# Nine instead of ten tables looked up by one-hot matmuls in a recommendation tower

## The chip, the cores and the metric

The kernel runs on one core of one Trainium2 chip. The metric is device time in microseconds (us) of one execution, smaller is better. The engines are TensorE (PE; its weight loads are listed apart as PEld), VectorE (DVE), ScalarE (ACT), GpSimd (POOL) and SyncE (SP), which work side by side and are held together by semaphores.

## What is computed

512 samples each name one row in each of 27 embedding tables. Every row has 128 numbers; the tables have 1,000 to 125,000 rows, and twelve of them (features 2, 3, 10, 11, 12, 14, 15, 17, 20, 21, 25, 26) have exactly 1,000. For every sample the 27 rows are multiplied with each other pairwise (351 dot products), and a small dense tower follows:

```python
e = jnp.stack([tbl_0[ids[:, 0]], ..., tbl_26[ids[:, 26]]], axis=1)   # 512 x 27 x 128
z = concatenate([bottom, pairs(einsum('bfd,bgd->bfg', e, e))], axis=1)  # 512 x (128 + 351)
h = concatenate([z, bottom], axis=1)                                   # 512 x 607
h = maximum(h @ W_top1 + b_top1, 0)                                    # 512
h = maximum(h @ W_top2 + b_top2, 0)                                    # 256
y = h @ W_top3                                                         # 512 x 1
```

All is float32.

## The kernel before

The 512 samples are four chunks of 128. The rows `e` are brought into the tile `ET`, with the 128 numbers of a row along the partitions, in two ways.

**Lookup by one-hot matmuls.** `plan_tables` (lines 46 to 63) takes `N_ONE_HOT` of the twelve smallest tables, and among all such choices the first one that leaves the other tables in the fewest runs of neighbours (a run has at most four). For each chosen table n, SP loads the whole table (`tbl`, 500 KB) and the ids, spread over all partitions (`ids_b`, 128 KB), lines 240 to 251; five tables are held at a time, so from the sixth on a load waits until DVE and ACT are done with the table five earlier. A table is eight blocks of 125 rows. ACT rounds the table (`high`, line 330) and makes one or two of the eight one-hot blocks, alternately from table to table (`ACT_BLOCKS`, lines 341 and 346); DVE makes the other seven or six (line 432) and the remainder of the rounding (`low`, line 429). PE then runs 16 matmuls of 512 columns per table (line 520), for all four chunks at once, and ACT moves the result into `ET` (line 351). Two lookup banks are used in turn: lookup n waits until ACT has moved lookup n-2. ACT's order by hand is: round table n+1, its one-hot blocks, move lookup n-1.

**Gathers.** All other tables are gathered by POOL, chunk after chunk, one indirect DMA of 128 rows for each table and chunk (line 286), into `rows`. The tables of one run are transposed by PE together (`transpose_run`, line 488) into one of two banks, and moved to `ET` by DVE (runs with an even number) or ACT (odd), line 299. The gathers are in the order of the chunks and features; those of the third and fourth chunk wait until the transposes two chunks earlier have read the buffer. The transposes of the first chunk stand between the lookups on PE (one run behind each of lookups 1 to 6), the others between the matmuls of the chunk before.

**Chunks.** When all lookups are moved (`lookup_moved`), PE begins with the first chunk: pair products (`gram_unit`, line 565, two units of 32 matmuls; in the last chunk four of 16), which DVE and ACT move to `Z` (line 320); then DMAs of SP pack `Z` into full tiles (line 228 and, for the rest, line 234; for the last chunk two of them are POOL's), and the dense layers follow (lines 541 and 497; the sum at the end is DVE's, line 448). The order on each engine is written out by hand; on PE the dense layers of chunk c-1 stand between the pair products of chunk c. In the loop, the last two runs of the last chunk are transposed after the third chunk's dense layer 1 (line 621). SP loads the weights after the last table (lines 252 to 259).

With ten one-hot tables the planner takes features 2, 3, 10, 11, 12, 14, 15, 20, 21 and 26. Seventeen tables are left, in six runs: [0, 1], [4 to 7], [8, 9], [13], [16 to 19], [22 to 25]. The last chunk's last run is cut in two, [22, 23, 24] and [25].

Of the kernel before, what the change touches and what calls it, by code (L numbers as in the profile page):

```python
# [14 lines left out]
P = 128  # L15
QUAD = 32
PER_GRAM = P // QUAD
N_ONE_HOT = 10
WARM_UP = (20, 14)
TABLE_RING = 5  # L20
TABLE_K = 8
# [24 lines left out]
def plan_tables(vocab):  # L46

    least = min(vocab)
    small = [f for f in range(len(vocab)) if vocab[f] == least and least % TABLE_K == 0 and least < ONE_HOT_ROWS]

    def runs_without(one_hot):
        runs = []
        for f in range(len(vocab)):
            if f in one_hot:
                continue
            if runs and runs[-1][-1] == f - 1 and len(runs[-1]) < 4:
                runs[-1].append(f)
            else:
                runs.append([f])
        return runs  # L60

    one_hot = min(combinations(small, N_ONE_HOT), key=lambda fs: len(runs_without(fs)))
    return one_hot, runs_without(one_hot)


def dlrm_tower_kernel(nc, bottom_t, ids, ids_t, tables, w1_ab, w1_tiles, w2, b2, w3, out):
# [25 lines left out]
    one_hot, all_runs = plan_tables([t.shape[0] for t in tables])  # L92
    act_blocks = [ACT_BLOCKS[n % 2] for n in range(N_ONE_HOT)]
    ACT_HOT_BY = [sum(act_blocks[:n + 1]) for n in range(N_ONE_HOT)]
    DVE_HOT_BY = [(n + 1) * TABLE_K - ACT_HOT_BY[n] for n in range(N_ONE_HOT)]

# [10 lines left out]
    BETWEEN = [3, 2, 0]  # L107
    EARLY_RUNS = min(N_ONE_HOT - 1, RUNS[0])
    DVE_LATER = max(N_ONE_HOT - 4, 0)
    slot = {f: i for i, f in enumerate(f for run in runs[0] for f in run)}  # L110
# [579 lines left out]
```

## Time and profile before

| | us |
|---|---|
| three timed runs | 133.65, 140.04, 141.34; median 140.04 |
| the profiled execution, own time | 132.32 |
| its span, first to last instruction | 130.5 |
| mean granted TensorE clock in it | 0.987 of full |

All rows below are from the one profiled execution and count from the start of its span. L286 is line 286 of the kernel. Busy time is that of an engine's instructions; "idle before" is the time that the engine stood still ahead of an instruction, with the one that ended it. The chain of waits follows the work that ended last back to the start. PE's matmuls are pipelined, so its instructions in a timeline can overlap.

### The profile page before, as it was taken

The page shows a single profiled execution, that of the slowest core. Times are in us where ns is not written, and L with a number is a line of the kernel's source. Part 1 is how long each engine was busy: PE and PEld are TensorE (multiplying, and loading weights), DVE is VectorE, ACT ScalarE, POOL GpSimd, SP SyncE. Part 2 cuts the span into 40 slices and gives each one's busy share as a digit, 9 for nine tenths or more (in the row PEclk, how much of TensorE's full clock was granted, in tenths as well). Part 3 has the DMA queues.
Part 4 walks back from the last instruction along what each step waited for, and adds up shares of the span by engine and source line. Part 5 has one row for each costly group of instructions (what it writes and reads, how often), then busy time and mean ns, then how long its engine had stood idle before and what let it go on. Part 6 is the DMA issues. An engine that isn't in the chain of part 4 may idle for free.

```text
span 130.5 us, 2000 instructions
## 1 busy us (share of the span) xinstructions
PE 107.0 (82%) x680; PEld 93.3 (71%) x680; DVE 71.4 (55%) x216; ACT 65.0 (50%) x152; POOL 74.3 (57%) x76
## 2 busy tenths in 40 slices
PE   6508999999899997793937999959999547999392
PEld 6404788788688885592937999939999447999291
DVE  5218989999999997007171070570606510589001
ACT  7319767979969986107061082530626203486020
POOL 2878888788788888777787777777830000000200
PEclk9999999999999999999998699999999999999999
DMA  4898999999939774122122221222210000000000
GB/s 37 164 241 235 229 199 270 246 260 245 239 97 271 256 252 128 40 65 54 47 60 61 58 62 44 60 65 55 65 40 0 16 6 0 5 0 0 19 0 1
DMA packets 7071, 13.67 MB, mean 105 GB/s; under 512 B 2132, under 2 KB 4340, under 8 KB 7062
## 3 DMA queue, kind: packets, MB, share of 16 engines
q1 hardware_dynamic: 4822, 9.08, 27.6%
q0 software_dynamic: 2240, 4.47, 13.5%
q8 instruction: 5, 0.08, 0.2%
q14 instruction: 4, 0.03, 0.1%
HBM read 13.30 MB, written 0.00 MB: 102 GB/s over the span
## 4 chain that ended last, share of the span: by engine, by line
PE 59%; ACT 11%; DVE 10%; DMA 8%; issue 6%; SPq 4%; ACTq 0%; DVEq 0%
PE pG L565 23%; PE pG L520 22%; PE pH L541 9%; DVE Z L320 7%; DMA tbl<-in_tbl 5%; SPq L228 3%; ACT away L341 3%; DMA Z<-Z 3%; ACT hot L346 3%; PE pT L488 2%; ACT Z L320 2%; PE pF L497 1%; DVE ET L299 1%; ACT ET L351 1%; PE pT L541 1%
## 5 line engine op out<-in xcount | busy, mean ns | idle before, releaser
L286 POOL DMA_INDIRECT rows<-in_tbl,ids_sb x68 | 72.6, 1068 | 21.8 <-issue 20.4
L320 DVE COPY Z<-pG 26x96 f32<-26x96 f32 (+1 forms) x80 | 19.5, 244 | 34.6 <-PE pG L565 33.6
L565 PE MATMUL pG<-ET 128*122 128x104 f32 x256 | 32.2, 285 | 2.9 <-issue 1.4
L565 PEld LDWEIGHTS pG<-ET 128*122 128x122 f32 x256 | 31.2, 200 | 4.1 <-DVE ET L299 1.9
L320 ACT COPY Z<-pG 26x96 f32<-26x96 f32 (+1 forms) x80 | 18.6, 232 | 27.2 <-PE pG L565 26.2
L432 DVE TENSOR_SCALAR hot<-ids_b,row_f 125x512 fp32r<-125x512 int16 x65 | 29.1, 473 | 3.0 <-DMA ids_b<-in_ids_t 3.0
L520 PE MATMUL pG<-hot,high 125*128 125x512 f32 x80 | 24.8, 428 | 6.7 <-ACT high L330 5.3
L520 PEld LDWEIGHTS pG<-hot,high 125*128 125x128 f32 x80 | 15.4, 200 | 12.2 <-ACT high L330 5.6
L520 PE MATMUL pG<-hot,low 125*128 125x512 f32 x80 | 22.3, 402 | 0.0
L429 DVE TENSOR_TENSOR low<-tbl,high 125x256 fp32r<-125x256 f32 x40 | 16.4, 411 | 3.0 <-ACT high L330 3.0
L520 PEld LDWEIGHTS pG<-hot,low 125*128 125x128 f32 x80 | 15.6, 195 | 3.4
L330 ACT CAST high<-tbl 125x1024 fp32r<-125x1024 f32 x10 | 10.5, 1052 | 10.7 <-PE pG L520 5.6
L488 PE MATMUL pT<-ident,rows 128*128 128x128 f32 x68 | 10.5, 274 | 5.6 <-DVE ET L299 3.5
L228 POOL DMA_DIRECT2D Z<-Z x1 | 0.6, 563 | 24.4 <-DVE Z L320 24.4
L541 PE MATMUL pH<-Z,W1Z 128*128 128x128 f32 x84 | 10.2, 277 | 4.9 <-DMA Z<-Z 4.9
L541 PEld LDWEIGHTS pH<-Z,W1Z 128*128 128x128 f32 x84 | 9.7, 192 | 5.5 <-DMA Z<-Z 5.5
L488 PEld LDWEIGHTS pT<-ident,rows 128*128 128x128 f32 x68 | 8.0, 141 | 7.2 <-issue 6.6
L341 ACT ACTIVATE away<-ids_b,row_f 125x512 f32<-125x512 int16 x15 | 10.8, 722 | 0.2
L299 DVE COPY ET<-pT 128x256 f32<-128x256 f32 (+2 forms) x13 | 6.4, 493 | 7.8 <-PE pT L488 7.6
L380 ACT ACTIVATE H1T<-pH 128x256 f32<-128x256 f32 x7 | 2.4, 381 | 14.8 <-PE pH L541 14.8
L346 ACT ACTIVATE hot<-away 125x512 fp32r<-125x512 f32 x15 | 9.5, 632 | 0.5
L351 ACT COPY ET<-pG 128x512 f32<-128x512 f32 x10 | 5.9, 603 | 3.5 <-PE pG L520 3.5
(35 smaller groups left out, 51.3 us busy)
## 6 DMA issues: line engine op xcount, KB each, us to landing
tbl<-in_tbl SPq DMA_DIRECT2D x10, 448.0 KB
ids_b<-in_ids_t SPq DMA_DIRECT2D x10, 128.0 KB, 6.4
rows<-in_tbl,ids_sb POOLq DMA_INDIRECT x68, 3.3
W1Z<-in_w_tiles SPq DMA_DIRECT2D x1, 768.0 KB, 4.4
tbl<-in_tbl SPq DMA_DIRECT2D x10, 52.0 KB
W1A_B<-in_w_ab SPq DMA_DIRECT2D x1, 512.0 KB, 3.7
W2S<-in_W_top SPq DMA_DIRECT2D x1, 512.0 KB, 6.4
botT<-in_bottom_t SPq DMA_DIRECT2D x1, 256.0 KB, 4.1
```

Of the source, the lines that this page charges most:

```text
L286: pool.indirect_dma_start(out=rows[:, c % 2, slot[f], :], out_offset=None, in_=tables[f][:, :], in_offset=bass.IndirectOffsetOnAxis(ap=ids ...
L299: engine_copy(ET[:, c, :, f0:f0 + n, :].rearrange("d q f a -> d f q a"), pT[pt_order.index((c, i)) % 2][:, 0:n * P].rearrange("d (f q a) - ...
L320: last = engine_copy(to[:, :, STAGE - n:STAGE, :, s, :], of[:, :, 0:n, :, :])
L330: nc.scalar.copy(high[0:TP, n % 2, :, :], tbl[0:TP, n % TABLE_RING, :, :]).then_inc(high_done, 1)
L341: nc.scalar.activation(away[0:TP, :], ids_b[0:TP, n % TABLE_RING, :], ACT.Abs, scale=-1.0, bias=row_f[0:TP, k:k + 1]).then_inc(away_done, 1)
L346: nc.scalar.activation(hot[0:TP, n % 2, k, :], away[0:TP, :], ACT.Relu, scale=-1.0, bias=1.0).then_inc(hot_act_done, 1)
L429: nc.vector.tensor_tensor(low[0:TP, n % 2, at, :], tbl[0:TP, n % TABLE_RING, at, :], high[0:TP, n % 2, at, :], ALU.subtract).then_inc(low_ ...
L432: nc.vector.tensor_scalar(hot[0:TP, n % 2, k, :], ids_b[0:TP, n % TABLE_RING, :], row_f[0:TP, k:k + 1], None, ALU.is_equal).then_inc(hot_d ...
L488: last = nc.tensor.transpose(bank[:, x * P:(x + 1) * P], rows[:, c % 2, slot[f], :], ident[:, :])
L520: last = nc.tensor.matmul(lookup_bank(n), part[0:TP, n % 2, k, :], hot[0:TP, n % 2, k, :], start=x == 0 and k == 0, stop=x == 3 and k == T ...
L541: done = nc.tensor.matmul(bank[:, at * P:(at + 1) * P], weights[:, k * P:(k + 1) * P], acts, start=first and clears, stop=last, skip_group ...
L565: last = nc.tensor.matmul(pG[0:GRAM_ROWS, at:at + PER_GRAM * COLS], four.rearrange("d s f -> d (s f)")[:, 0:GRAM_ROWS], four[:, :, 1:FEAT] ...
```

## The change

One constant of the planner is 9 instead of 10. With it the planner takes features 2, 3, 10, 11, 12, 15, 20, 21 and 26; feature 14 is gathered, in a run with feature 13. There are again six runs, and the fourth of them (run 3, counted from 0) has two tables instead of one: [13, 14]. Each chunk has 18 gathers and 18 transposes instead of 17. The places that are derived from the constant follow: lookups 0 to 8 instead of 0 to 9, of which the one that falls away (n = 9) has two of ACT's blocks; still six transpose runs between the lookups (`EARLY_RUNS`); `DVE_LATER` is 5 instead of 6, which moves no run.

```diff
 QUAD = 32
 PER_GRAM = P // QUAD
-N_ONE_HOT = 10
+N_ONE_HOT = 9
 WARM_UP = (20, 14)
 TABLE_RING = 5
```

## Rows read from the trace of the kernel before

**Rows 1.** The page, part 1: busy time, share of the span and instructions of each engine.
```profile
PE 107.0 (82%) x680; PEld 93.3 (71%) x680; DVE 71.4 (55%) x216; ACT 65.0 (50%) x152; POOL 74.3 (57%) x76
```

**Rows 2.** The page, part 4: shares of the chain that ended last, by line.
```profile
PE pG L565 23%; PE pG L520 22%; PE pH L541 9%; DVE Z L320 7%; DMA tbl<-in_tbl 5%; SPq L228 3%; ACT away L341 3%; DMA Z<-Z 3%; ACT hot L346 3%; PE pT L488 2%; ACT Z L320 2%; PE pF L497 1%; DVE ET L299 1%; ACT ET L351 1%; PE pT L541 1%
```

**Rows 3.** The chain in order of time (start us, us, what), around the last lookup.
```profile
42.32 3.83 PE pG L520 x16
...
49.98 0.49 ACT ET L351
...
50.52 3.92 PE pG L520 x16
54.44 0.72 issue
55.16 3.87 PE pG L565 x32
```

**Rows 4.** Timeline of PE (start us, us, instructions, idle before): lookups 5, 9 and later waits.
```profile
33.83 1.20 PE L520 MATMUL pG<-hot,high 125*128 125x512 f32 x4 [0.42 <-ACT ET L351]
...
50.52 1.19 PE L520 MATMUL pG<-hot,high 125*128 125x512 f32 x4 [0.76 <-ACT ET L351]
...
68.48 0.63 PE L488 MATMUL pT<-ident,rows 128*128 128x128 f32 x4 [2.02 <-ACT ET L299]
69.83 5.39 PE L565 MATMUL pG<-ET 128*122 128x104 f32 x32 [0.72 <-issue]
...
85.93 1.06 PE L488 MATMUL pT<-ident,rows 128*128 128x128 f32 x8 [0.81 <-DVE ET L299]
87.73 3.85 PE L565 MATMUL pG<-ET 128*122 128x104 f32 x32 [0.73 <-DVE ET L299]
...
102.89 0.63 PE L488 MATMUL pT<-ident,rows 128*128 128x128 f32 x4 [0.50 <-DVE ET L299]
106.19 2.94 PE L541 MATMUL pH<-Z,W1Z 128*128 128x128 f32 x24 [2.68 <-DMA Z<-Z]
108.98 0.60 PE L488 MATMUL pT<-ident,rows 128*128 128x128 f32 x4
```

**Rows 5.** Timeline of POOL: the 6th, 30th, 34th and 68th gather.
```profile
9.46 0.94 POOL L286 DMA_INDIRECT rows<-in_tbl,ids_sb  x1 [0.30 <-issue]
...
46.38 1.32 POOL L286 DMA_INDIRECT rows<-in_tbl,ids_sb  x1 [0.30 <-issue]
...
52.62 0.94 POOL L286 DMA_INDIRECT rows<-in_tbl,ids_sb  x1 [0.30 <-issue]
...
95.07 0.94 POOL L286 DMA_INDIRECT rows<-in_tbl,ids_sb  x1 [0.30 <-issue]
```

**Rows 6.** Stretches: length; busy us (count) of PE, PEld, DVE, ACT, POOL; clock, DMA share, GB/s.
```profile
10.20:51.50 41.30, 39.90 (x165) 30.96 (x166) 40.80 (x108) 34.23 (x52) 33.08 (x28) 1.00 0.86 227
66.00:69.80 3.80, 1.08 (x9) 0.63 (x6) 2.77 (x9) 2.82 (x10) 2.88 (x4) 1.00 0.21 53
71.20:72.60 1.40, 1.40 (x9) 1.40 (x9) 0.00 (x0) 0.00 (x0) 0.95 (x2) 0.50 0.25 61
```

**Rows 7.** Line L286, stretch 51.3 to 98 us: issue of a gather to its landing.
```profile
DMA to landing us min/median/max: 2.4/2.5/3.5
```

**Rows 8.** Groups of line L299 by shape, ACT's moves of a run.
```profile
L299 ACT COPY ET<-pT 128x512 f32<-128x512 f32 x7 | 4.2, 603 | 2.4 <-PE pT L488 2.3
...
L299 ACT COPY ET<-pT 128x128 f32<-128x128 f32 x4 | 1.1, 268 | 0.9 <-PE pT L488 0.9
```

**Rows 9.** Timeline of SP: the last weight load, packing of the second and third chunk.
```profile
43.62 0.51 SPq L259 DMA_DIRECT2D W3S<-in_W_top  x1
...
85.36 3.08 SPq L228 DMA_DIRECT2D Z<-Z  x4
...
101.08 3.06 SPq L228 DMA_DIRECT2D Z<-Z  x4
```

**Rows 10.** DMA issues, KB each, us from issue to landing: the last weight load.
```profile
W3S<-in_W_top SPq DMA_DIRECT2D x1, 128.0 KB, 6.7
```

## The prediction, written before the result was known

> **What bounds the kernel now.** I read the page's shares first, then the chain that ended last, then each engine's timeline where the chain changes hands. PE is busy 82% of the span and POOL 57% [rows 1]. By line, nearly half of the chain is PE at pair products (L565, 23%) and at lookups (L520, 22%); no gather is in it [rows 2]. So the lookup stage, 11 to 54.44 us, is a serial stretch in front of everything: the first pair product starts at 55.16, 0.72 us after the last lookup, which is ACT's move of the result [rows 3].
>
> Inside the stage PE and ACT take turns. A lookup takes PE 3.92 us. Where the next table has two ACT blocks, ACT's rounding, blocks and move last longer than that, and PE stands still until ACT has moved an older result: 0.42 us before lookup 5, 0.76 us before lookup 9 [rows 4]; the chain goes through ACT's move just there [rows 3]. DVE is close behind, busy 40.80 of 41.30 us [rows 6], but it ends no long wait.
>
> POOL is the second thing to see. It works through its 68 gathers one after the other, without a wait for anybody after the first. From the 6th (9.46) to the 30th (46.38) they are 36.92/24 = 1.538 us apart, from the 34th (52.62) to the 68th (95.07) 42.45/34 = 1.2485 us [rows 5]. In the late stretch a gather lands 2.5 us after its issue, 3.5 at most [rows 7], so the last one is there at about 97.6, while PE reaches the last runs' transposes at 108.98 [rows 4]: 11.4 us of slack.
>
> **The change part by part.**
>
> *Lookup 9 goes.* PE was free of lookup 8 at 50.52 - 0.76 = 49.76 [rows 4] and ended lookup 9 at 54.44 [rows 3]. Lookups 0 to 8 with their loads, blocks and waits are the same instructions in the same order. Behind lookup 8 only ACT's move is left, as it was behind lookup 9, and that is again 0.72. The first pair product moves from 55.16 to 50.48: **-4.68 us**, of which 3.92 is PE's own work and 0.76 the wait for ACT's two blocks. The lower bound is the 3.92 alone.
>
> *Four transposes come.* One per chunk, in run 3. In the first chunk it stands behind lookup 4, where PE then waits 0.42 for ACT anyway [rows 4]; ACT's longer move of that run lies inside the lookups too. In the others, PE waits after run 3 for a move to free the bank: 2.02, 0.81 and 0.50 us [rows 4]. One more transpose takes 0.63/4 = 0.16 us and is hidden in each. Without that cover it would be 4 x 0.16 = 0.6 us in all. ACT's move of run 3 grows from 128 to 256 columns: (603 - 268)/3 = 112 ns more per 128 columns [rows 8]. In the second chunk, PE waits for just this move (68.48, released by ACT's ET) [rows 4], so it counts: **+0.11 us**. In the third and fourth, the release is DVE's move of run 2, so ACT's does not count.
>
> *Weights.* The last weight load is issued at 43.62 [rows 9] and lands 6.7 us later [rows 10], at 50.3. PE asks for the weights only after its first unit of pair products, 50.48 + 3.87 = 54.35 in the new time. So they would be in time even if they came no sooner; they come sooner, as SP has one table less to wait for. Cost nothing.
>
> *Four gathers come.* The new kernel has 72. The slow spacing ends when the lookup stage's traffic ends. DVE's 40.80 us for ten tables are 4.1 per table, so the stage's slow spell is some 4.1 us shorter; 4.1/1.538 = 2.7 gathers become 0.29 us quicker each, 0.8 in all (an estimate; at least 0, which puts the 34th at 52.62). The 34th gather then starts at 51.8, the 72nd at 51.8 + 38 x 1.2485 = 99.2, and lands at 101.7 (at 103.5 with both unkind bounds). The new due time is 108.98 - 4.4 = 104.6. Slack 2.9 us, 1.1 at worst, instead of 11.4. Before that, the last chunk's run 4 needs the 68th: 51.8 + 34 x 1.2485 + 2.5 = 96.7 against 102.89 - 4.4 = 98.5; even if late, PE stands 2.68 us right behind it waiting for the packing [rows 4]. The third chunk's last run needs the 54th: 51.8 + 25.0 + 2.5 = 79.3 against 85.93 - 4.5 = 81.4. The second chunk's last, the 36th, starts at 51.8 + 2.5 and lands at 56.8, against 68.48 - 4.7 = 63.8. So the gathers cost nothing, but their cover shrinks to about 3 us; what they cost when it is gone stands with the rivals.
>
> On the spacing there is a page to weigh. The Trainium skill (SBUF — State Buffer, section "SBUF: two separate sides") says that GpSimd and certain DVE instructions take one pair of ports in turn, and that GpSimd cannot write the descriptors of its DMAs meanwhile. By it the slow spacing belongs to DVE's one-hot work and must end with it; the DMA share of 0.86 in the same stretch [rows 6] would explain it as well. Both stop with the lookup stage, so the sum is the same, but only the page's reading excludes that the four extra gathers themselves bring the slow spacing back later.
>
> *Packing meets the gathers.* In the old kernel the third chunk's packing (101.08) ran after the last gather; in the new one it begins at 96.6 with gathers under way until 101.7, and PE waits for it (2.68 idle) [rows 4]. SP's four issues took 3.08 us beside gathers and 3.06 without [rows 9], so the issue is not touched. For the transfers, the nearest row is that of the gathers, 2.5 as a rule and 3.5 at most [rows 7]: between 0 and 1.0 us. I take **+0.2**, near the lower end, since the packed pieces are small beside a DMA share of 0.21 [rows 6].
>
> *Sum.* -4.68 + 0.11 + 0.20 = -4.37 us. The profiled execution took 132.32 in its own time (span 130.5), so 127.95 for a run like it, 3.3% less. The three timed runs lie 1.3 to 9.0 above the profiled one, and no row of the profile says what they add; I take it to be the same for both kernels. From the median: 140.04 - 4.37 = 135.7.
>
> **The rivals.**
>
> *The clock takes it back.* In the second unit at 69.83, 32 pair products took 5.39 instead of 3.85 us (87.73) [rows 4]: the granted clock stood at 0.50, the 1.2 GHz level, at 71.20 to 72.60, after PE had been busy only 1.08 of 3.80 us [rows 6]. One such fall costs 1.54 us. Other gaps were not followed by a fall: behind the 2.68 us before 106.19, 24 matmuls took 2.94, 0.12 each, as the 32 of 3.85 did [rows 4]. All later gaps start 4.4 us earlier in the new kernel, and two of them may now be followed by one: 127.95 + 2 x 1.54 = 131.0, within 2%. For it: the 9 us between runs of one kernel. Against: the gaps are no longer than before. It can as well take the one fall away: 126.4. The Trainium skill (TensorE: Matmul & The Clock Gate, "What's actually happening") says that activity is judged in periods which don't start with the kernel; by that the shift alone can move a fall to another gap or remove it, and repeated runs of one kernel differ. The trace shows one fall and many gaps without, which agrees but is one run.
>
> *The gathers become the bound in part.* With a late spacing p, the 72nd lands at 51.8 + 38p + 2.5. It is late from p = (104.6 - 54.3)/38 = 1.32 on, 6% above the 1.2485 of the trace. At p = 1.40 it is 2.9 late: 130.9, within 2%. For it: a cover of under 3 us after 72 gathers; against: the 34 steps of the late stretch average 1.2485, and a gather takes 0.94 at its begin and at its end [rows 5].
>
> *The gathers become the bound altogether: slower.* From p = 1.44 on they eat more than the 4.37. The price is at hand: if the spacing stays at 1.538 to the end, the 72nd starts at 52.62 + 38 x 1.538 = 111.1 and lands at 113.6, 9.0 late: 136.95 for a run like the profiled one, 3.5% slower. The old kernel would not even notice (52.62 + 34 x 1.538 + 2.5 = 107.4, due at 108.98). For it: 24 gathers did run at that spacing. Against: what ran beside those, DVE's one-hot work and the table loads, is over by then.
>
> *The planner's choice adds a run* (seven transposes' waits instead of six) is out: feature 14 joins 13, and there are six runs as before.
>
> **How the numbers follow.** The removal with the gathers hidden: 0.70. The clock: 0.14. The gathers in part: 0.08. The gathers altogether: 0.08. A change of 2%, some 2.7 us, is about what a measurement of this kernel can tell from none. The forecast's own spread, from 126.4 (the fall gone) to 129.5 (132.32 - 3.92 + 0.11 + 1.0, 2.1% less), is faster throughout; of the clock and the partial case 0.03 end faster as well, 0.19 within 2%, and the last case is slower. Faster 0.73, same 0.19, slower 0.08. The predicted time is 135.7, from the median shown. The range must hold what the timed runs add: from 127.0, a run like the profiled one with part of the fall gone, to 139.0, the slowest run's 141.34 - 4.37 = 137.0 plus 2 for a fall or late gathers.
>
> **What would show it right or wrong.** Right: the first pair product at about 50.5; 72 gathers, the late ones 1.25 apart, the last issued near 99; PE's wait at the last runs' transposes still not for a DMA of rows; the packing wait before the third chunk's dense layer near 2.7; the whole chain from the first pair product on 4.4 earlier. Wrong: a wait of PE (L488) for rows, late spacing above 1.32, new stretches at the 1.2 GHz level, or a first pair product that did not move by at least 3.9.

## The result and the profile after

Ten timed runs of the new kernel took 126.76 to 133.75 us, median **129.45**; ten of the kernel before, beside them, 132.66 to 141.34, median 138.05. The ratio goes by each kernel's quick runs alone, those within 1.5% of its quickest (only two of the new kernel, mean 127.63, and four of the one before, mean 133.29, 5.7 us apart): **0.9575**, 95% interval 0.9436 to 0.9715; the medians of all ten are 8.6 us apart, a ratio of 0.938. The forecast's direction and range (127.0 to 139.0) hold; its point, 135.7, is 6.2 too high. The new kernel's own profiled execution took 134.36 in its own time, longer than each of the ten (span 132.6, mean granted clock 0.897); why is what its rows show.

First, PE's timeline after the change: the first lookup's first instruction, then the places of [rows 4] (start us, us, instructions, idle before):

```profile
10.73 0.80 PE L520 MATMUL pG<-hot,high 125*128 125x512 f32 x1 [6.04 <-ACT high L330]
...
51.72 3.85 PE L565 MATMUL pG<-ET 128*122 128x104 f32 x32 [0.72 <-issue]
...
58.44 0.41 PE L488 MATMUL pT<-ident,rows 128*128 128x128 f32 x2 [2.22 <-DVE ET L299]
58.68 5.32 PE L565 MATMUL pG<-ET 128*122 128x104 f32 x32
...
66.68 0.63 PE L488 MATMUL pT<-ident,rows 128*128 128x128 f32 x4 [2.02 <-ACT ET L299]
68.03 5.39 PE L565 MATMUL pG<-ET 128*122 128x104 f32 x32 [0.72 <-issue]
...
84.13 1.06 PE L488 MATMUL pT<-ident,rows 128*128 128x128 f32 x8 [0.70 <-DVE ET L299]
85.93 3.85 PE L565 MATMUL pG<-ET 128*122 128x104 f32 x32 [0.73 <-DVE ET L299]
...
101.08 0.63 PE L488 MATMUL pT<-ident,rows 128*128 128x128 f32 x4 [0.39 <-DVE ET L299]
104.10 5.49 PE L541 MATMUL pH<-Z,W1Z 128*128 128x128 f32 x24 [2.39 <-DMA Z<-Z]
109.38 0.96 PE L488 MATMUL pT<-ident,rows 128*128 128x128 f32 x4
...
124.04 2.93 PE L541 MATMUL pH<-Z,W1Z 128*128 128x128 f32 x12 [2.16 <-DMA Z<-Z]
```

The waits stand where they stood: 2.02 us for ACT's move of a run, 0.70 and 0.39 for DVE's, 2.39 for the packing; no transpose waits for a DMA. The last runs' transposes (109.38) follow their predecessors without a gap. But four stretches behind waits run at half speed, the first two for a part of their length: 5.32 and 5.39 us for 32 pair products that take 3.85 at 85.93, 5.49 for 24 matmuls that took 2.94 before [rows 4], 2.93 for the 12 at 124.04. Such a stretch is called a fall (of the clock) below. Together the four cost 1.54 + 1.54 + 2.55 + 1.33 = 7.0 us (12 matmuls take 1.60 in the kernels below, and the unit of 5.32 takes 3.78).

The stretches of the same trace, with the granted clock in the third column from the right, as in [rows 6]:

```profile
10.20:17.20 7.00, 6.22 (x12) 4.00 (x13) 6.49 (x17) 5.27 (x8) 5.48 (x6) 0.50 0.87 228
46.00:50.50 4.50, 4.50 (x22) 3.72 (x21) 3.06 (x8) 1.26 (x3) 3.58 (x4) 1.00 0.18 48
58.00:62.00 4.00, 3.56 (x20) 3.59 (x20) 0.72 (x2) 0.39 (x1) 3.09 (x4) 0.61 0.23 63
106.00:110.00 4.00, 4.00 (x20) 4.00 (x20) 0.00 (x0) 0.37 (x2) 0.00 (x0) 0.50 0.00 0
```

0.50 is the 1.2 GHz level, and 0.61 a stretch that has a part at it; each comes behind one of PE's waits (2.22 us before 58.44, 2.39 before 104.10). The first stretch shows the same at the first lookup, after PE had been idle for 6.04 us since its warm-up. Last, POOL, as in [rows 5] (here the 6th, 31st to 34th and 72nd gather):

```profile
9.28 0.94 POOL L286 DMA_INDIRECT rows<-in_tbl,ids_sb  x1 [0.30 <-issue]
...
46.93 1.26 POOL L286 DMA_INDIRECT rows<-in_tbl,ids_sb  x1 [0.30 <-issue]
48.49 1.39 POOL L286 DMA_INDIRECT rows<-in_tbl,ids_sb  x1 [0.30 <-issue]
50.19 0.94 POOL L286 DMA_INDIRECT rows<-in_tbl,ids_sb  x1 [0.30 <-issue]
51.44 0.95 POOL L286 DMA_INDIRECT rows<-in_tbl,ids_sb  x1 [0.30 <-issue]
...
98.87 0.94 POOL L286 DMA_INDIRECT rows<-in_tbl,ids_sb  x1 [0.31 <-issue]
```

72 gathers, the 34th at 51.44 (forecast 51.8), the last at 98.87 (99.2), (98.87 - 51.44)/38 = 1.248 us apart, as in [rows 5]. And two steps of the chain:

```profile
66.16 0.38 ACT ET L299
...
102.38 1.68 DMA Z<-Z
```

ACT's longer move of run 3 is 0.38, 0.11 more than the 0.268 of [rows 8]. The last packing DMA of the third chunk took 1.68.

### The profile page after: what moved, and what is told of

The parts are those of the page before. It is cut to its first block, busy times and chain, and to the rows that moved or that the text cites. A ratio compares the mean times of both kernels' runs of the same rounds, so it can differ in the third digit from the quotient of the medians.

```text
span 132.6 us, 1954 instructions
## 1 busy us (share of the span) xinstructions
PE 109.8 (83%) x668; PEld 96.9 (73%) x668; DVE 68.3 (52%) x206; ACT 61.4 (46%) x146; POOL 77.1 (58%) x80
## 4 chain that ended last, share of the span: by engine, by line
PE 64%; ACT 8%; DMA 8%; DVE 8%; issue 5%; SPq 4%; ACTq 0%; DVEq 0%
PE pG L565 25%; PE pG L520 22%; PE pH L541 12%; DVE Z L320 6%; DMA tbl<-in_tbl 6%; SPq L228 3%; DMA Z<-Z 3%; PE pT L488 2%; ACT away L341 2%; ACT hot L346 2%; ACT Z L320 2%; PE pF L497 1%; DVE ET L299 1%; PE pT L541 1%; ACT high L330 1%
## 5 line engine op out<-in xcount | busy, mean ns | idle before, releaser
L286 POOL DMA_INDIRECT rows<-in_tbl,ids_sb x72 | 75.4, 1047 | 22.8 <-issue 21.0
L565 PE MATMUL pG<-ET 128*122 128x104 f32 x256 | 33.7, 293 | 2.7 <-issue 1.4
L565 PEld LDWEIGHTS pG<-ET 128*122 128x122 f32 x256 | 32.7, 209 | 4.0 <-issue 2.0
L432 DVE TENSOR_SCALAR hot<-ids_b,row_f 125x512 fp32r<-125x512 int16 x59 | 27.1, 483 | 3.5 <-DMA ids_b<-in_ids_t 3.2
L520 PE MATMUL pG<-hot,high 125*128 125x512 f32 x72 | 22.8, 435 | 6.7 <-ACT high L330 6.0
L520 PEld LDWEIGHTS pG<-hot,high 125*128 125x128 f32 x72 | 14.0, 201 | 11.4 <-ACT high L330 6.2
L520 PE MATMUL pG<-hot,low 125*128 125x512 f32 x72 | 20.5, 409 | 0.0
L541 PE MATMUL pH<-Z,W1Z 128*128 128x128 f32 x84 | 14.1, 341 | 4.6 <-DMA Z<-Z 4.6
L541 PEld LDWEIGHTS pH<-Z,W1Z 128*128 128x128 f32 x84 | 13.3, 251 | 5.2 <-DMA Z<-Z 5.2
L520 PEld LDWEIGHTS pG<-hot,low 125*128 125x128 f32 x72 | 14.5, 202 | 3.2
L429 DVE TENSOR_TENSOR low<-tbl,high 125x256 fp32r<-125x256 f32 x36 | 14.8, 411 | 3.1 <-ACT high L330 3.1
L488 PE MATMUL pT<-ident,rows 128*128 128x128 f32 x72 | 11.3, 280 | 5.3 <-DVE ET L299 3.3
L488 PEld LDWEIGHTS pT<-ident,rows 128*128 128x128 f32 x72 | 8.8, 146 | 7.1 <-issue 6.3
L299 DVE COPY ET<-pT 128x256 f32<-128x256 f32 (+2 forms) x13 | 6.4, 494 | 10.3 <-PE pT L488 10.2
L299 ACT COPY ET<-pT 128x512 f32<-128x512 f32 (+2 forms) x12 | 6.2, 518 | 3.3 <-PE pT L488 3.2
```

The costliest lines, as they stand in the source:

```text
L286: pool.indirect_dma_start(out=rows[:, c % 2, slot[f], :], out_offset=None, in_=tables[f][:, :], in_offset=bass.IndirectOffsetOnAxis(ap=ids ...
L299: engine_copy(ET[:, c, :, f0:f0 + n, :].rearrange("d q f a -> d f q a"), pT[pt_order.index((c, i)) % 2][:, 0:n * P].rearrange("d (f q a) - ...
L429: nc.vector.tensor_tensor(low[0:TP, n % 2, at, :], tbl[0:TP, n % TABLE_RING, at, :], high[0:TP, n % 2, at, :], ALU.subtract).then_inc(low_ ...
L432: nc.vector.tensor_scalar(hot[0:TP, n % 2, k, :], ids_b[0:TP, n % TABLE_RING, :], row_f[0:TP, k:k + 1], None, ALU.is_equal).then_inc(hot_d ...
L488: last = nc.tensor.transpose(bank[:, x * P:(x + 1) * P], rows[:, c % 2, slot[f], :], ident[:, :])
L520: last = nc.tensor.matmul(lookup_bank(n), part[0:TP, n % 2, k, :], hot[0:TP, n % 2, k, :], start=x == 0 and k == 0, stop=x == 3 and k == T ...
```

## The experiments

Two theories. **A:** the lookup stage gives what was worked out, and everything that the runs differ by on top is falls of TensorE's clock behind PE's waits. **B:** the spread and the surplus (8.6 us between the medians instead of 4.4) come from elsewhere, the loads or the gathers. The first edit puts idle matmuls into PE's waits, so that PE is never idle for long:

```diff
+FILL = (30, 28, 10, 10, 36, 30)
...
+            def fill(n, bank):
+                for x in range(n):
+                    nc.tensor.matmul(bank[:, 0:P], warm[:, :], warm[:, :], start=True, stop=True)
...
+                    if c == 0 and waiting[0] == 2:
+                        fill(FILL[0], pF)
...
+                if c == 0:
+                    fill(FILL[1], pF)
+                if c == 1:
+                    fill(FILL[2], pH)
...
+                    fill_moved(FILL[4], c)
                     wait_packed(c)
```

The same stands ahead of the second and third chunk's first pair products (`FILL[3]`, 10 matmuls) and of the last packing wait (`FILL[5]`, 30). `fill_moved` writes to the pair products' bank, after waiting for the moves that the packing needs anyway. In these kernels line numbers are higher: L529 is the lookup (L520), L574 the pair product (L565), L550 dense layer 1 (L541), L489 the transpose (L488), L505 the idle matmuls.

**Nine tables, filled.** 

> The new kernel with idle matmuls (zeros, written to a PSUM bank that nobody uses at the time) in PE's waits behind the lookups: 30 and 28 in the two long waits of the first chunk, 10 each in the short ones, 36 and 30 before the two packing waits. Theory A (the lookup stage gives 4.4 us; what the runs differ by, and what the measured gain has on top of 4.4, are falls of TensorE's clock behind PE's waits): granted clock near 1.0 behind the lookups, all runs within 1 us of each other, median 126.4 (span 124.6). Rival B (the spread and the surplus come from somewhere else, such as loads or gathers): runs still spread over some 5 us around 129.5.

Measured: six runs, 125.83 to 127.03, median 126.01; the profiled one has a mean granted clock of 1.0 and a span of 124.0. Its PE timeline:

```profile
10.07 3.12 PE L529 MATMUL pG<-hot,high 125*128 125x512 f32 x4 [5.13 <-ACT high L331]
...
17.16 1.09 PE L529 MATMUL pG<-hot,high 125*128 125x512 f32 x4
...
50.34 3.85 PE L574 MATMUL pG<-ET 128*122 128x104 f32 x32 [0.72 <-issue]
...
65.14 3.85 PE L574 MATMUL pG<-ET 128*122 128x104 f32 x32 [0.17 <-issue]
...
96.77 0.66 PE L489 MATMUL pT<-ident,rows 128*128 128x128 f32 x4 [0.49 <-DMA rows<-in_tbl,ids_sb]
...
99.70 2.94 PE L550 MATMUL pH<-Z,W1Z 128*128 128x128 f32 x24 [0.26 <-DMA Z<-Z]
...
116.98 1.60 PE L550 MATMUL pH<-Z,W1Z 128*128 128x128 f32 x12 [0.38 <-DMA Z<-Z]
```

Behind the lookups all matmuls run at full speed. The first lookup's are slow here too (four took 3.12 us, four later ones 1.09), although the granted clock of this trace reads 1.00 from 9 to 16 us: the clock column does not show every slow stretch, and the durations are the surer sign.

**Ten tables, filled.** 

> The kernel before with the same idle matmuls at the same places. Theory A: runs within 1 us of each other, median 130.8 (132.32 less the one fall of 1.54 us in its profile), so that nine tables are 4.4 us quicker than ten once the clock stays up. Rival B: still two groups of runs near 133 and 139, and a difference from the nine-table kernel of 6 to 8 us.

Measured: six runs, 131.07 to 132.31, median 131.32. Its PE timeline:

```profile
55.27 3.85 PE L574 MATMUL pG<-ET 128*122 128x104 f32 x32 [0.72 <-issue]
...
69.96 3.85 PE L574 MATMUL pG<-ET 128*122 128x104 f32 x32 [0.17 <-issue]
...
101.49 0.63 PE L489 MATMUL pT<-ident,rows 128*128 128x128 f32 x4 [0.50 <-DVE ET L300]
...
104.90 2.94 PE L550 MATMUL pH<-Z,W1Z 128*128 128x128 f32 x24 [0.78 <-DMA Z<-Z]
...
122.21 1.60 PE L550 MATMUL pH<-Z,W1Z 128*128 128x128 f32 x12 [0.40 <-DMA Z<-Z]
```

The spread of both kernels shrinks from 7.0 and 8.7 us to 1.2 (1.1 to 3.1 in the other kernels below that are filled at all places), and both become quicker by filling. B falls: loads and gathers were not touched. The difference is 131.32 - 126.01 = 5.3 us, where A said 4.4. Row against row: the first pair product comes 4.93 earlier, the second chunk's (65.14, 69.96) 4.82, the dense layer behind the packing 5.20, the last dense layer 5.23. Of the 4.93, 0.53 are the first lookup's begin, 10.07 in the one and 10.60 in the other, with the first table's landing; the step from 4.82 to 5.20 is the last packing DMA, 1.68 in the one and 2.07 in the other.

**The gathers taken away.** The filled nine-table kernel, with

```diff
                     for f in run:
+                        if f == LEFT_OUT:
+                            continue
```

for feature 14; its transposes read feature 13's rows instead. 

> The filled nine-table kernel without the four gathers of feature 14 (its column in the pair products is made from feature 13's rows; transposes and moves stay). Theory A (the four gathers are hidden by a slack of some 3 us): the same time as with them within 0.3 us, except 0.2 if they disturb the packing. Rival C (the gathers cost on the path): 1 to 3 us quicker than with them.

Measured: 125.78 (124.92 to 126.93) against 126.01: no difference that the spread lets through. The four gathers cost nothing that can be seen here; 1 us would show, a few tenths would not.

**The gathers added alone.** Four gathers behind the last one of the filled ten-table kernel, into a new tile. 

> The filled ten-table kernel with four more gathers behind the last one (feature 14's rows, into a tile that nobody reads): the added gathers alone, no lookup removed. Theory A (gathers cost nothing while the slack lasts): no slower than ten tables filled (131.3). Theory A with the packing's reading (the last packing DMA landed in 1.68 us beside gathers and in 1.97 to 2.07 without): 0.3 to 0.4 quicker, 130.9 to 131.0, with that DMA at 1.68. Rival C (each gather costs): 1 to 5 us slower.

Measured: 131.46 (130.63 to 131.77) against 131.32: again nothing. The last packing DMA of the third chunk in its chain of waits, with the last of those gathers (102.13, landing some 2.5 us later) still under way:

```profile
103.39 2.01 DMA Z<-Z
```

2.01 and not 1.68: gathers beside it do not make the packing quicker. Nor does the expectation read the 1.68 rightly: in the new kernel's profile that DMA (102.38) began after the last gather had landed (98.87 + 2.5), and in the filled nine-table kernel it took 1.68 beside the gathers:

```profile
97.97 1.68 DMA Z<-Z
```

**One table less still.** 

> Eight one-hot tables, filled the same way; 19 gathers per chunk in six runs. Theory A: the lookup stage is 3.8 us shorter, but the slack of the gathers was only about 3 us, and eight tables take it away twice (stage earlier by 3.8, last gather later by 4.2): rows come some 5 us late, PE's transposes wait for DMA rows, 1.3 us slower than nine tables, 127.7. Rival D (the gathers have more cover than worked out): another 3.8 us quicker, 122.6.

Measured: 130.54 (129.30 to 131.32), 4.5 slower than nine tables. PE's timeline shows the place:

```profile
81.98 1.12 PE L489 MATMUL pT<-ident,rows 128*128 128x128 f32 x4 [4.24 <-DMA rows<-in_tbl,ids_sb]
...
100.64 0.55 PE L489 MATMUL pT<-ident,rows 128*128 128x128 f32 x3 [1.17 <-DMA rows<-in_tbl,ids_sb]
```

The third chunk's last run waits 4.24 us for its rows, the last chunk's 1.17: 5.4 together, where some 5 was expected. It costs more than the 1.3 net that was expected, because in this trace the stage gave 2.7 (first pair product at 47.63, against 50.34) and not 3.8, the first lookup having begun 0.76 late, and because the long wait is followed by slow matmuls (1.12 us for four transposes that take 0.63).

**A longer warm-up.** `WARM_UP = (20, 80)` in the filled nine-table kernel. 

> Nine tables filled, and 100 instead of 34 warm-up matmuls ahead of the first lookup, so that PE is not idle for 5 us before it. If the first lookup's slow matmuls (0.43 to 0.48 us each instead of 0.23) hold up the lookup stage, 1 to 1.5 us quicker than 126.0: 124.5 to 125. If DVE, busy nearly without a gap in that stage, sets its length, 0.3 us or less.

Measured: 127.78 (126.86 to 128.31), 1.8 slower, a miss for both readings. From the first lookup to the first pair product it took 40.09 us, against 40.27 without. That does not tell the two readings apart, as the first lookup's matmuls stayed slow (the 13.91 row, 1.07 at full speed), though PE had been idle for only 1.63 us ahead of it. The loss shows elsewhere:

```profile
13.91 1.91 PE L529 MATMUL pG<-hot,low 125*128 125x512 f32 x4
...
98.17 0.66 PE L489 MATMUL pT<-ident,rows 128*128 128x128 f32 x4 [1.31 <-DMA rows<-in_tbl,ids_sb]
```

```profile
116.18 3.01 DMA Z<-Z
```

This trace ends 2.3 us after that of the filled kernel. 0.6 of it is there at the first pair product, as the first lookup began 0.8 late (10.84). Run 4 of the last chunk then waits 1.31 us for its rows, since the 34th gather began at 53.13 instead of 51.55; the dense layer behind it is 1.1 late. The last 1.1 us are in the last packing DMA (3.01 instead of 1.89). Whether more idle matmuls delay any of these, and why, was not tried. This kernel was timed in another set of runs than the one it is compared with; the ten-table kernel with idle gathers, timed in the same set as this one, lay within 0.2 us of its partner.

**Filling at the packing only.** 

> Nine tables with idle matmuls only ahead of the two packing waits (36 and 30), none in the first chunk's waits. Theory A (the falls behind the two packing waits cost up to 4.4 us in the new kernel's profile, those in the first two chunks up to 3.1): no fall behind the packing, runs between 126 and 129.1, median about 128. Rival B (the clock is set elsewhere): as without filling, 129.5 with runs to 133.7.

Measured: 129.66 (129.47 to 131.43). PE's timeline:

```profile
58.11 5.12 PE L574 MATMUL pG<-ET 128*122 128x104 f32 x32
...
67.26 5.39 PE L574 MATMUL pG<-ET 128*122 128x104 f32 x32 [0.72 <-issue]
...
103.34 2.94 PE L550 MATMUL pH<-Z,W1Z 128*128 128x128 f32 x24 [0.38 <-DMA Z<-Z]
...
120.62 1.60 PE L550 MATMUL pH<-Z,W1Z 128*128 128x128 f32 x12 [0.38 <-DMA Z<-Z]
```

Behind the two filled waits the matmuls run at full speed (2.94, 1.60); behind the two unfilled ones of the first chunk they don't (5.12, 5.39). The falls stand where the filling is not. The median is 1.7 above the expected 128 and no better than the unfilled kernel's 129.45. Perhaps most unfilled runs had no fall at the packing to be filled away: five of them, 129.0 to 129.6, have the same mean clock of 0.973 as this execution. That is not shown, for the mean does not tell where the falls were: the filled ten-table profile has 0.974 with no fall behind the lookups.

**The kernel before, once more.** 

> The kernel before once more, for another trace of it. Theory A: its time is 130.5 plus the falls of the clock, each to be found behind one of PE's waits; at a mean clock of 0.90 four or five falls of 1.3 to 2.6 us together. Rival B: a slow run shows longer loads, gathers or copies at an undisturbed clock.

Measured: 139.1 (span 137.3), 6.8 above the execution of [rows 3]. PE's timeline and two stretches:

```profile
55.16 3.85 PE L565 MATMUL pG<-ET 128*122 128x104 f32 x32 [0.72 <-issue]
...
62.13 5.32 PE L565 MATMUL pG<-ET 128*122 128x104 f32 x32
...
71.49 6.44 PE L565 MATMUL pG<-ET 128*122 128x104 f32 x32 [0.72 <-issue]
...
90.43 3.85 PE L565 MATMUL pG<-ET 128*122 128x104 f32 x32 [0.73 <-DVE ET L299]
...
108.95 5.49 PE L541 MATMUL pH<-Z,W1Z 128*128 128x128 f32 x24 [2.74 <-DMA Z<-Z]
...
128.83 2.93 PE L541 MATMUL pH<-Z,W1Z 128*128 128x128 f32 x12 [2.19 <-DMA Z<-Z]
```

```profile
71.00:77.50 6.50, 6.01 (x30) 6.04 (x31) 0.00 (x0) 0.39 (x1) 4.97 (x6) 0.52 0.23 60
109.00:115.00 6.00, 6.00 (x28) 5.86 (x28) 0.00 (x0) 0.52 (x2) 0.00 (x0) 0.52 0.00 0
```

The first pair product starts at 55.16, to the hundredth where it started in the 130.5 us execution [rows 3]. All that this execution has more lies behind it: 1.54, 2.59, 2.55 and 1.33 us in four stretches, 8.0 together; 137.3 - 8.0 = 129.3, and the filled kernel's span is 129.2. The 68th gather starts at 96.53, against 95.07 [rows 5], long before the transposes behind 108.95 that need it.

**The place of the tiles.** The tile of gathered rows made one table larger. 

> Ten tables filled, with the tile of gathered rows one table larger than used (18 instead of 17), so that all tiles behind it, Z among them, lie where they lie with nine tables. With ten tables the last packing DMA of the third chunk took 1.97, 2.07 and 2.01 us, beside gathers and without; with nine 1.68. If the place of the tiles makes the difference: 1.68 and some 0.35 quicker than 131.3. If something else does: 2.0 and no change.

Measured: 131.04 (130.31 to 133.39), the DMA 1.89. 

> Nine tables filled with the same tile one table larger (19). If the place of the tiles decides: the packing DMA may go back to 2.0 us, some 0.3 slower than 126.0; if it doesn't: 1.68 and no change. Either way the runs lie close together, near 126, as theory A has it.

Measured: 126.10 (125.05 to 126.99), the DMA 1.92. Neither reading is borne out; what makes that DMA 1.68 in four kernels and 1.89 to 2.07 in five stays open. It is worth 0.4 us at most. With 1.89 and 1.92, these two kernels have nearly the same DMA, and their medians are 4.9 us apart.

The spread of 3.1 us with ten tables is not all clock: two of the ten runs have 3.2 and 3.3 us outside the span, the others 1.8 to 2.1.

## Why the prediction was right, and where it was not

*The lookup stage (-4.68).* From the first lookup to the first pair product, five traces with ten tables have 44.89, 44.67, 44.61, 45.11 and 45.36 us, mean 44.9; six with nine have 40.99, 40.27, 39.80, 40.41, 40.09 and 40.34, mean 40.3. **4.6 us**: the term was right. In the new kernel's own profile the first pair product moved by 3.44 us only, to 51.72, and by the prediction's own words less than 3.9 is a sign of being wrong. Of the missing 1.24 us, 0.46 is a later begin of the first lookup (10.73 instead of 10.27) and 0.78 the longer stage, nearly all of it in the first lookup's slow matmuls (7.76 us to the second lookup, 7.01 before). The other such sign that came true is new stretches at the 1.2 GHz level.

*Transposes and weights.* The four transposes were hidden, and ACT's longer move cost the 0.11 that it was put at (the lead shrinks from 4.93 to 4.82 between the two filled kernels). Weights were never waited for.

*Gathers (0).* Shown from both sides: four taken away and four added change nothing. The small remaining cover was real as well: with eight tables it is overdrawn by 5.4 us, and with nine and the clock up, the last chunk's run 4 already waits 0.49 us for its rows (96.77 above), where 1.8 us of slack was worked out; the packing wait hides it, as foreseen.

*The spacing.* The slow spacing goes with DVE's work, which this trace can tell from the loads. At 46.00 to 50.50 the DMA share was down to 0.18, and the gathers at 46.93 and 48.49 still took 1.26 and 1.39. DVE's last instruction in that stretch ended at 49.06:

```profile
48.38 0.68 DVE L458 TENSOR_TENSOR W1AB<-W1A_B 128x512 f32<-128x512 f32 x1
```

The next gather, at 50.19, and those behind it took 0.94 or 0.95. The Trainium skill (SBUF — State Buffer, "SBUF: two separate sides") has GpSimd locked out of a shared pair of ports, and unable to write the descriptors of its DMAs, while certain DVE instructions run; the trace agrees.

*Packing (+0.2).* Wrong in sign: the DMA took 1.68 instead of 1.97 in the new kernel and PE's wait 2.39 instead of 2.68, and no row tells why.

*What the runs add (7.7 us, taken as the same for both kernels).* This is the step that failed. It stood as an unknown between the profiled execution and the median; it is, nearly all of it, falls of the clock, whose number differs from run to run, at 1.3 to 2.6 us each. Against the filled kernels the median of before carried 138.05 - 131.32 = 6.7 us of them, that of the new kernel 129.45 - 126.01 = 3.4. So of the 8.6 us between the medians 5.3 are the kernel (4.9 between the two padded ones) and 3.3 the falls. That the new kernel has fewer by its nature is not shown: in the four sets of runs beside the experiments the kernel before had medians of 138.05, 137.93, 133.94 and 133.38, and the new one was timed in the first set alone. The rival "the clock takes it back" named the right mechanism with the right unit, but weighed it chiefly as a loss of the new kernel, when the old one's median was already full of it. For a run without falls the sum gives 127.95 - 1.54 = 126.4; the filled kernel has 126.0. So the direction and the kernel's own gain follow from the mechanism that was forecast. That the median of 129.45 lies inside the range is owed to its width of 12 us: the prediction gave the low end, 127.0, to a run like the profiled one, not to a median.

Two executions of the kernel before both reach the first pair product at 55.16 and are 6.8 us apart at the end. The Trainium skill (TensorE: Matmul & The Clock Gate, "What's actually happening") has the periods in which activity is judged run independently of the kernel; the two executions agree with that.

**The kernel that beats both** is nine tables with filled waits: 126.0 us against 129.45, with a spread of 1.2 us instead of 7.0.

## What to carry to other kernels

Where a kernel's runs spread by several per cent, look for matmuls at half speed behind PE's waits before asking what an edit gave; fill the waits in both versions and compare those. When work is moved from one engine to another, write down the slack of the engine that receives it: here one table took 8.5 of 11.4 us by the prediction's working, from both ends at once (the lookups end sooner, the gathers later), and the next one overdrew it by 5.4.

## What was not expected

Some 150 idle matmuls on zeros (36 in 2.17 us) were worth 3.4 us of median with nine tables and, by the set of runs that is taken for the kernel before, 2.1 to 6.7 with ten, at most more than the change itself. The kernel with 66 of them more in its warm-up was 1.8 us slower, for a cause that is open. And a packing DMA of the same size took 1.68 to 2.07 us in kernels that treat it alike.
